# A two-block transformer on one core: 96 steps written out, weight parts kept in DRAM, and a rearranged first part

### Which function is being tuned?

```python
# x: (64 sequences, 64 tokens, 128), ctx_1024 likewise; all float32
x = x + _L0_xattn_ref(_layernorm(x), ctx, ctx, ...)     # gated mixing, 4 heads, once
x = x + _L0_ffn_ref(_layernorm(x), ...)                 # 6 layers:
    for i in range(DEPTH):                              # DEPTH = 6
        x = attn_layer(shift_tokens(x), Wqkv[i], ...) + x   # 16 heads of 64, window 32, l2norm and rotary on q, k
        x = ffn_layer(shift_tokens(x), ln_g[i], ..., W1[i], b1[i], W2[i], b2[i]) + x
    # attn_layer: qkv = x @ Wqkv;  q, k = rotary(l2norm(q) * qs), rotary(l2norm(k) * ksc)
    #             softmax(q k^T * 8, masked) @ v @ Wo
    # ffn_layer:  layernorm, a, gate = split(xn @ W1 + b1);  a * gelu(gate) @ W2 + b2
```

### What was edited?

All five engines' programs are written out: the loops over q and over layers become Python loops, so every wait has a constant count and every slice is static. The weight split of layers 1 to 5 moves to the layer before: in steps 4 to 9 ScalarE and GpSimd cut one 512-column part per step, both parts go to DRAM, and at the layer's end they come back by DMA straight into `w_hi` and `w_lo`. In the first part the two 128x512 products of `weight_rows` become 32 products of 64x64 per unit, `x_centre` goes from VectorE to GpSimd, the context means are taken later and in two pieces, the products for the biases come earlier, and there are more warming products. The tables of scales are stored once instead of twice.

```diff
+        w_cut = sb("w_cut", [128, 512], F32R)
+        w_parts = nc.dram_tensor("w_parts", (2, 6, 128, 512), F32, kind="Internal").ap()
...
-            with sp.Fori(0, DEPTH - 1) as L:
-                sp.wait_ge(whi_done, 6 * L + 6)
...
+            def put_parts(L):
+                for i in range(6):
+                    sl = slice(WCOL[i], WCOL[i] + 512)
+                    sp.wait_ge(hi_cut, 6 * L + i + 1)
+                    if L > 0:
+                        sp.wait_ge(w_in[i], 32 * L)
+                    sp.dma_start(w_parts[0, i], w_cut[:].bitcast(F32)).then_inc(hi_put, 16)
+                    sp.wait_ge(lo_cut, 6 * L + i + 1)
+                    sp.dma_start(w_parts[1, i], w_raw[:, sl]).then_inc(lo_put, 16)
...
+            def get_parts(L):
+                for u in range(6):
+                    sl = slice(WCOL[u], WCOL[u] + 512)
+                    sp.wait_ge(qkv_mm, 6 * NTILE * L + 6 * NTILE - 5 + u)
+                    sp.dma_start(w_hi[:, sl].bitcast(F32), w_parts[0, u]).then_inc(w_in[u], 16)
+                    sp.dma_start(w_lo[:, sl].bitcast(F32), w_parts[1, u]).then_inc(w_in[u], 16)
...
+            def cut_lo_at(q, L, cut):
+                if cut and FIRST_CUT <= q < FIRST_CUT + 6:
+                    i = q - FIRST_CUT
+                    sl = slice(WCOL[i], WCOL[i] + 512)
+                    pool.wait_ge(hi_cut, 6 * L + i + 1)
+                    gps.tensor_tensor(w_raw[:, sl], w_raw[:, sl], w_cut[:].bitcast(F32), ALU.subtract).then_inc(lo_cut, 1)
...
+            def cut_hi_at(q, L, cut):
...
+                    nc.scalar.copy(w_cut[:], w_raw[:, sl]).then_inc(hi_cut, 1)
...
-            for q in range(5):
-                step(q, q, 0)
-            with pe.Fori(5, NQUAD) as q:
-                step(q, q, 0)
-            with pe.Fori(1, DEPTH) as L:
+            for L in range(DEPTH):
                 for q in range(5):
                     step(NQUAD * L + q, q, L)
-                with pe.Fori(5, NQUAD) as q:
+                for q in range(5, NQUAD):
                     step(NQUAD * L + q, q, L)
...
                 if a == 0 and first:
-                    pe.wait_ge(whi_done, 6 * L + u + 1)
-                    pe.wait_ge(wlo_done, 6 * L + u + 1)
+                    if L == 0:
+                        pe.wait_ge(whi_done, u + 1)
+                        pe.wait_ge(wlo_done, u + 1)
+                    else:
+                        pe.wait_ge(w_in[u], 32 * L)
...
-                for h in range(2):
-                    chosen = ident[:, 64 * h + 8 * u:64 * h + 8 * u + 8].unsqueeze(2).broadcast_to([128, 8, 64])
-                    mm(TP[h][:, :], gro[:, 3, :], chosen, start=False, stop=True, skip_group_check=True)
                 for c in range(8):
                     for k in range(2):
                         for b in range(2):
                             r, o = 64 * k + 8 * u + c, c * 64
+                            mm(TP[k][HALVES[b], o:o + 64], gro[HALVES[k], 3, 64 * b:64 * b + 64],
+                               ident[HALVES[k], r:r + 1].broadcast_to([64, 64]), start=False, stop=True, skip_group_check=True)
...
-            bias_products(3, DEPTH)
+            warm(6)
             x1_transposes(UNITS - 1)
```

More of the change, by code:

```diff
@@ L35 @@
 NEWTON = 9
+FIRST_CUT = 4
 PAIRS = DEPTH * NQUAD
@@ L110, in transformer_program @@
         rot_base = sb("rot_base", [128, 4 * DH])
-        scales = sb("scales", [128, DEPTH, 4, DH])
+        scales = sb("scales", [128, DEPTH, 2, DH])
         tabs = sb("tabs", [128, 4 * DH])
@@ L176, in transformer_program @@
         x1_bank = [TP[0]] * 5 + [LAST_X1] * 3
-        shift_sums = SC[1][:, 448:448 + 6 * DEPTH]
+        shift_sums = QKV[1][:, 448:448 + 6 * DEPTH]
         xlT = [xT[:, u * 512:(u + 1) * 512] for u in range(UNITS)]
@@ L187, in transformer_program @@
         stat16 = [tiny[:, 536 + 16 * k:552 + 16 * k] for k in range(8)]
-        c_sum, c_mean, h_size, h_rate = stat16[0:2], stat16[2:4], stat16[4:6], stat16[6:8]
+        h_size, h_rate = stat16[4:6], stat16[6:8]
+        c_means = nwt[:].rearrange("p a n -> p (a n)")[:, 0:16 * UNITS]
         w1_all = [w1_raw[:]] + [flat_pt[:, 528 + 682 * k:528 + 682 * (k + 1)] for k in range(2)]
@@ L230, in transformer_program @@
         wlo_done, tabs_ready, vec_ready = sem("wlo_done"), sem("tabs_ready"), sem("vec_ready")
+        hi_cut, lo_cut, hi_put, lo_put = sem("hi_cut"), sem("lo_cut"), sem("hi_put"), sem("lo_put")
+        w_in = [sem(f"w_in{u}") for u in range(6)]
         ld_bias, bias_mm, gain_ready, w1_ready = sem("ld_bias"), sem("bias_mm"), sem("gain_ready"), sem("w1_ready")
@@ L243, in mid, with four @@
             return ap.unsqueeze(1).broadcast_to([ap.shape[0], n, ap.shape[1]])
+        def four(t):
+            return t[:].rearrange("p (k v n) -> p k v n", k=2, v=2)
         def g3(ap, n):
@@ L294, in local, with later @@
             return (q - d) % NQUAD if isinstance(q, int) else q - d
-        def chained(L):
-            return not isinstance(L, int) or L == DEPTH
+        def later(L):
+            return L > 0
         def free(eng, users):
@@ L331, in _ @@
                 rep = src.partition_broadcast(128)
-                sp.dma_start(scales[:, :, 2 * k, :], rep).then_inc(ld_tab, 16)
-                sp.dma_start(scales[:, :, 2 * k + 1, :], rep).then_inc(ld_tab, 16)
+                sp.dma_start(scales[:, :, k, :], rep).then_inc(ld_tab, 16)
             sp.dma_start(w_raw[:], wqkv[0]).then_inc(ld_wqkv, 16)
@@ L336, in _ @@
             sp.dma_start(w2_s[:], w2[0]).then_inc(ld_w2, 16)
-            with sp.Fori(0, DEPTH - 1) as L:
-                sp.wait_ge(whi_done, 6 * L + 6)
-                sp.wait_ge(wlo_done, 6 * L + 6)
-                sp.dma_start(w_raw[:], wqkv[bass.ds(L + 1, 1)].rearrange("o p n -> (o p) n")).then_inc(ld_wqkv, 16)
+            def put_parts(L):
[7 more added lines that the diff above has]
+                    sp.dma_start(w_parts[1, i], w_raw[:, sl]).then_inc(lo_put, 16)
+                sp.wait_ge(hi_put, 96 * L + 96)
+                sp.wait_ge(lo_put, 96 * L + 96)
@@ L343, in _, with next_layer @@
+            def get_parts(L):
[4 more added lines that the diff above has]
+                    sp.dma_start(w_lo[:, sl].bitcast(F32), w_parts[1, u]).then_inc(w_in[u], 16)
+            def next_layer(L):
                 sp.wait_ge(wo_mm, NQUAD * L + NQUAD)
-                sp.dma_start(wo_s[:], wo[bass.ds(L + 1, 1)].rearrange("o p k n -> (o p) k n")).then_inc(ld_wo, 16)
+                sp.dma_start(wo_s[:], wo[L + 1]).then_inc(ld_wo, 16)
@@ L346, in _ @@
                 sp.wait_ge(vec_ready, L + 1)
                 sp.wait_ge(w1_ready, L + 1)
-                sp.dma_start(w1_raw[:], w1[bass.ds(L + 1, 1)].rearrange("o p n -> (o p) n")).then_inc(ld_w1, 16)
+                sp.dma_start(w1_raw[:], w1[L + 1]).then_inc(ld_w1, 16)
                 sp.wait_ge(w2_mm, NQUAD * L + NQUAD)
-                sp.dma_start(w2_s[:], w2[bass.ds(L + 1, 1)].rearrange("o p k n -> (o p) k n")).then_inc(ld_w2, 16)
+                sp.dma_start(w2_s[:], w2[L + 1]).then_inc(ld_w2, 16)
@@ L351, in _ @@
+            sp.wait_ge(whi_done, 6)
+            sp.wait_ge(wlo_done, 6)
+            sp.dma_start(w_raw[:], wqkv[1]).then_inc(ld_wqkv, 16)
+            for L in range(DEPTH - 1):
+                put_parts(L)
+                if L < DEPTH - 2:
+                    sp.dma_start(w_raw[:], wqkv[L + 2]).then_inc(ld_wqkv, 16)
+                get_parts(L)
+                next_layer(L)
             ov = out.rearrange("(p t) d -> t p d", t=TOK)
@@ L370, in _, with x_centre @@
                               pattern=[[-1, 128]], channel_multiplier=1).then_inc(const_made, 1)
+            def x_centre(u):
+                if not unit(u):
+                    return
+                pool.wait_ge(x_meaned, u + 1)
+                since(pool, xt_mm, u - 1)
+                gps.tensor_tensor(g3(x_cent[u % 2], D), g3(xtok[:, tiles(u)], D), bc(x_mean[u % 2], D),
+                                  ALU.subtract).then_inc(x_centred, 1)
             def centre_values(u):
                 pool.wait_ge(c_meaned, u + 1)
-                gps.tensor_tensor(vst[:, 16 * u:16 * u + 16, 0:XD], g3(ctok[:, tiles(u)], XD), bc(c_mean[u % 2], XD),
+                gps.tensor_tensor(vst[:, 16 * u:16 * u + 16, 0:XD], g3(ctok[:, tiles(u)], XD), bc(c_means[:, 16 * u:16 * u + 16], XD),
                                   ALU.subtract).then_inc(c_centred, 1)
@@ L413, in normalise_x1, with split_lo @@
                                   ALU.mult).then_inc(y_normed, 1)
-            def split_lo(L, i):
-                pool.wait_ge(whi_done, 6 * L + i + 1)
+            def split_lo(i):
+                pool.wait_ge(whi_done, i + 1)
                 sl = slice(WCOL[i], WCOL[i] + 512)
@@ L463, in normalise, with step @@
                                   ALU.mult).then_inc(pn_ready, 1)
[L465 to L470, removed]
+            def cut_lo_at(q, L, cut):
[4 more added lines that the diff above has]
```

(152 more changed lines are left out.)

4 lines of the change are left out of this document (removed).

### What does the profiler show before the change?

How to read it: one execution, slowest core, us unless ns; L and a number is a source line. 1 busy time by engine, 2 the same in 40 slices (tenths; PEclk the granted TensorE clock), 3 DMA queues, 4 the chain that set the end, 5 groups by cost and what they waited for, 6 DMA issues and landing times.

```text
span 2904.3 us, 106555 instructions
## 1 busy us (share of the span) xinstructions
PE 2803.0 (97%) x38735; PEld 2284.4 (79%) x38735; DVE 2644.7 (91%) x3955; ACT 2307.3 (79%) x4230; POOL 2361.8 (81%) x2207
## 2 busy tenths in 40 slices
PE   7889999999999999999999999999999999999998
PEld 3668888788888878888878888878888877888886
DVE  5589999999999999999999999989999999999995
ACT  3467888878888878888788888878888888888885
POOL 2678888888888888888888888888888888888883
PEclk8799999999999999999999999999999999999999
DMA  4000000000000000000000000000000000000001
GB/s 134 24 2 2 0 0 0 0 14 27 1 0 0 0 14 27 1 0 0 0 2 21 20 0 0 0 1 14 27 1 0 0 1 14 5 1 0 0 0 30
DMA packets 21369, 27.88 MB, mean 10 GB/s; under 512 B 4896, under 2 KB 18208, under 8 KB 20384
## 3 DMA queue, kind: packets, MB, share of 16 engines
q1 hardware_dynamic: 21152, 24.99, 2.7%
HBM read 22.89 MB, written 2.10 MB: 9 GB/s over the span
## 4 chain that ended last, share of the span: by engine, by line
PE 88%; issue 4%; DVE 4%; ACT 2%; POOL 2%; POOLq 0%; DVEq 0%; ACTq 0%
PE o L808 11%; PE s L764 7%; PE o L795 7%; PE o L747 6%; PE p L747 5%; PE s L777 5%; PE p L837 5%; PE p L673 5%; PE p L674 4%; PE p L675 4%; PE p L850 4%; PE s L837 3%; PE o L673 2%; PE o L674 2%; PE o L675 2%
## 5 line engine op out<-in xcount | busy, mean ns | idle before, releaser
L444 POOL TENSOR_TENSOR arena<-arena 128x512 f32<-128x512 f32 x768 | 974.8, 1286 | 56.5 <-POOL xs_lo L432 43.6
L453 POOL TENSOR_TENSOR arena<-arena,rinv 128x512 f32<-128x512 f32 x768 | 777.8, 1044 | 188.9 <-DVE rinv L1532 188.9
L1467 DVE TENSOR_REDUCE ss<-sq 128x8 f32<-128x512 f32 x768 | 498.5, 669 | 0.5 <-ACT sq L1094 0.5
L462 POOL TENSOR_TENSOR es<-es,sinv 128x1024 f32<-128x1024 f32 x192 | 365.2, 1902 | 115.3 <-DVE sinv L1573 108.0
L1122 ACT ACTIVATE es<-es 128x1024 f32<-128x1024 f32 x192 | 203.5, 1060 | 247.5 <-DVE es L1556 242.3
L808 PE MATMUL o<-oT,wo_s 128*128 128x256 f32 x1536 | 357.1, 385 | 0.0
L1480 DVE TENSOR_TENSOR arena<-p,tabs 128x1024 f32<-128x1024 f32 x288 | 350.2, 1216 | 7.1 <-ACT sq L1094 6.1
L1480 DVE TENSOR_TENSOR arena<-o,tabs 128x1024 f32<-128x1024 f32 x288 | 350.5, 1217 | 2.8 <-ACT sq L1094 2.2
L808 PEld LDWEIGHTS o<-oT,wo_s 128*128 128x128 f32 x1536 | 284.0, 190 | 41.2
L1547 DVE TENSOR_REDUCE smax<-s 128x16 f32<-128x1024 f32 x192 | 229.5, 1196 | 75.1 <-PE s L764 75.0
L673 PE MATMUL p<-w_hi,xs_hi 128*128 128x512 f32 x576 | 289.5, 503 | 1.8 <-ACT vt L1103 1.0
(11 more groups left out here) (235 smaller groups left out, 6809.0 us busy)
## 6 DMA issues: line engine op xcount, KB each, us to landing
w_raw<-in_wqkv SPq DMA_DIRECT2D x6, 1536.0 KB, 6.9
wo_s<-in_wo SPq DMA_DIRECT2D x6, 512.0 KB, 3.7
out_x<-xtok SPq DMA_DIRECT2D x8, 256.0 KB, 2.5
w_raw<-in_w SPq DMA_DIRECT2D x6, 341.0 KB, 4.0
xtok<-in_x SPq DMA_DIRECT2D x3, 512.0 KB, 7.1
arena<-in_ctx SPq DMA_DIRECT2D x3, 512.0 KB, 7.2
w_s<-in_w SPq DMA_DIRECT2D x6, 192.0 KB, 3.5
oT<-in_w SPq DMA_DIRECT2D x3, 341.0 KB, 5.6
```

The costliest lines, as they stand in the source:

```text
L444: gps.tensor_tensor(total, cosine, sine[:, :, ::-1, :], ALU.add).then_inc(add_done, 1)
L453: gps.tensor_tensor(g3(ad[:, c, :], DH), g3(ad[:, c, :], DH), bc(rinv[:, 8 * c:8 * c + 8], DH), ALU.mult).then_inc(rv_done, 1)
L462: gps.tensor_tensor(g3(es[:, a, :], S), g3(es[:, a, :], S), bc(sinv[:, a, :], S), ALU.mult).then_inc(pn_ready, 1)
L1467: v.tensor_reduce(ss[:, 8 * c:8 * c + 8], g3(sq[:, u, :], DH), AX_X, ALU.add).then_inc(ss_red, 1)
```

### How long did it take before?

| | |
|---|---|
| median of 3 runs | 2908.06 us (2906.86 to 2908.68) |
| profiled execution, its own time | 2906.13 us |
| span of the profiled execution | 2904.3 us |
| TensorE (PE) busy | 2803.0 us, 97% |
| VectorE (DVE) busy | 2644.7 us, 91% |
| GpSimd (POOL) busy | 2361.8 us, 81% |
| ScalarE (ACT) busy | 2307.3 us, 79% |
| instructions of the span | 106555 |
| instruction queues (q8 and q14) | 2.23 MB and 0.66 MB |
| chain that ended last | PE 88%, issue 4%, DVE 4%, ACT 2%, POOL 2% |

### What was predicted before the run?

The prediction took TensorE to bound the steps. Gains of 50 (five later layers) + 4 (first layer) + 6 (end) + 12 (first part) = 72 us gave 2836 us, range 2805 to 2870 us.

### What happened to the run time?

Run time went up by 1.0%.

The kernel became slower: 2938.89 us (median of 4 runs, 2934.32 to 2940.01) against 2908.37 us for the kernel before on the same chip; the ratio is 1.0101, 95% interval 1.0083 to 1.0118. The profiled execution took 2940.01 us, its span 2938.2 us.

The account below looks back on a forecast made before the run.

Parts of the forecast that it names:

- The step that failed: Layers 1 to 5: weight splitting moves from each layer's opening into six middle steps of ScalarE and GpSimd, said to have slack.
- The steady steps and the openings: Loop turns and layer openings: 10 of 11.7 us gained in each of five later layers, 50 us.
- 4 expected: First layer: its 11 loop turns go away, about 4 us gained.
- The 0.4 us that I had read for a turn of the inner loop: Later layers: 11 loop turns of 0.4 us each, read from steps of 28.17 us rolled and 27.77 us written out.
- constant waits: All engines' programs: making waits constant was, by itself, priced at nothing on TensorE.
- The 7 us lost at an opening: Later layers, where the outer loop turns: some 7 us per layer not steady work, including TensorE's 3.8 us wait for VectorE.
- The 6 us at the end: Kernel's end, where loops are left: some 6 us gained.
- The first part: Before the layers' steady work: earlier bias products, extra warming products and a subtraction moved to GpSimd gain 12 us.
- The way to the other side that I named: Program fetching falls behind TensorE by 1.5 us per step: 96 steps lose 144 us, 2980 us; slower overall had chance 0.07.
- the second risk: At each layer: the copy of weight parts through DRAM could arrive late, though it starts half a step ahead; no size given.

### Why was the prediction wrong?

The prediction said 2836 us, faster; measured were 2938.89 us, 1.0% slower. The sum of its gains held, though not its parts; it left out the waits that the new work brings with it, and they cost 103 us.

**The step that failed** is the sentence that the splitting of the weights moves "into six middle steps of ScalarE and GpSimd, which have slack"; it priced that move at nothing. The slack was there: cutting one part adds 0.62 us to ScalarE and 1.28 us to GpSimd in a step, and with the same work and a second buffer for the cut part (the two-buffer kernel below) the kernel took 2835.85 us. What counts is where the work stands. ScalarE's cut was put ahead of the exponent and has one buffer, which GpSimd frees late in its own step; GpSimd's next softmax scaling needs that exponent: a ring. So in the changed kernel ScalarE stood 5.9 us at its cut in a typical cut step and GpSimd 3.3 us at its scaling, and the step took 30.65 us instead of 27.62. In four layers the second cut waited 9.5 us for a store that SyncE issued only after the next layer's loads, and that step took 36 us. Moving the cut behind the exponent, with nothing else changed, gave 2838.08 us. That is the main cause: 2938.89 - 2835.85 = 103 us lost in 25 cut steps, against some 71 us gained everywhere else. By the first layer, where no loads stood ahead of the store and the second cut's step took 31.78 us, I estimate the late store's share at some 17 us (36.0 against 31.78 us, four times); the rest is the ring.

**What a stall cost beyond itself.** Of 101.9 us that the 25 steps were longer than in the two-buffer kernel, TensorE was idle for 76.3; for 25.6 us it was busy longer with the same products. Part of that is the clock: behind its 5.9 us stall the granted clock stood at 0.50 for 6 us (1.2 GHz instead of 2.4), and TensorE's busy time in that step and the next was 30.13 and 29.32 us instead of the 28.05 of a cut step at full clock. Over all layers I estimate this at some 15 us: 2.1 and 1.3 us in each of four layers, and 1.3 in the first, whose second long step was also busy for 29.31 us. The prediction looked at the clock in the first part alone.

**Why busy shares misled.** ScalarE was 79% busy and GpSimd 81%, and I read that as room for two microseconds. The diff held what the shares cannot show: a wait of ScalarE on `lo_cut`, a count that GpSimd raises near its step's end, ahead of an exponent that GpSimd needs right afterwards. Followed round once, this closes.

**The steady steps and the openings: right in sum, in part for another reason.** I expected 60 us from the loop turns, the openings and the end. The two-buffer kernel, in which the ring is open, has 64 us: 7.5 from the first layer's first output product to the second's (4 expected), 50.7 in the next four layers, 5.9 from there to the end. The 0.4 us that I had read for a turn of the inner loop was right: a step cost 28.02 us in the loop and 27.62 written out in the first layer, 28.17 and 27.77 in the later ones. What I left out are 0.15 us that every step inside the outer loop cost, written out or not; without loops all steady steps take 27.62 us. Over 80 steps that is an estimated 12 us, for which I had no term, since I priced constant waits at nothing; whether counts kept in registers or addresses cost the 0.15 us, no run parts. The 7 us lost at an opening I had placed where the outer loop turns, without parting the turn from the split of the weights. The runs part them: in the kernel before the later openings took 33.5 to 34.3 us and the first, which has no outer turn, 31.97; written out with the split left at the opening it is 32.04, and with the split moved away 28.34. So the split was worth 3.7 us of an opening and the outer turn some 2 (the granted clock was 0.90 to 0.95 in the openings with an outer turn, 1.00 in the others), and moving the split gains 17.7 us in all. The 6 us at the end are not where I put them: from the last but one output product to the end both kernels take 41.7 us; the 5.9 us are the turns of the last layer.

**The first part: right direction, too large.** Expected were 12 us; the first output product came 4.7 us earlier in the changed kernel and 6.1, 6.4 and 8.0 us earlier in the three others, whose first parts are the same. The granted clock between 84 and 150 us rose from 0.74 to 0.82 in the changed kernel and to between 0.87 and 0.90 in the others. That the sum of the gains came out at 71 us against 72 is thus partly luck: this part gave about half, the openings and steps more than I had counted. Which of the first part's changes gave what was not tried.

**The way to the other side that I named** was fetching the written-out program. It fell: 6.3 MB of instructions instead of 2.9 went through the instruction queues, and steady steps without a cut took 27.62 us in every layer, with TensorE busy throughout. The loop turns of before did not pay for fetching either: in some eight turns between 760 and 990 us the DMA moved 0 GB/s, the last number of the line below, so nothing was fetched; each turn still cost 0.4 us.

```profile
760.00:990.00 230.00, 225.96 (x3096) 187.25 (x3093) 215.83 (x318) 187.43 (x339) 193.36 (x180) 1.00 0.00 0
```

The Trainium skill, "Runtime: NRT & Kernel Launch", section "Instruction fetch mechanics", says that an engine fetches its next instructions by itself while it executes, and that a taken branch stalls for a fetch when its target is not among the pages already loaded. The first agrees with the 27.62 us of the written-out steps; the second is not what made the turns dear, since they fetched nothing.

The trip of the weight parts through DRAM, the second risk, was not late where I had feared it: the opening step fell from 34.34 to 28.35 us. Late was the way out, the first part's store, for which ScalarE stood 9.5 us in each of four layers.

### What carries over to other kernels?

Before moving work into an engine's slack, write down for each new wait who raises its count and what stands behind the wait, on both engines; if the way round closes within one step, slack does not help. Put a wait for another engine's late result behind everything that this engine needs soon; a second buffer does the same where there is room for it, but the order alone gave all but 2 us of it. Give stores that something waits for a place ahead of loads that may stand waiting in the same program; that is read from the trace, where such a store was issued right after the load, and was not tried by itself. And reckon that a stall of the engine that bounds the kernel can cost more than its length: here the granted clock was 0.50 for 6 us behind a stall of 5.9 us.

The Trainium skill, "Trainium Kernel Development and Optimization", section "Best Practices", advises double-buffering to overlap DMA with compute. It would have avoided this loss: two buffers took the time from 2938.89 to 2835.85 us here, mostly by opening a ring between two engines.

### What did the runs show of the hardware?

A program of 96 written-out steps on five engines, with 39235 matmuls, was not held up by its fetching, and its steady steps repeat within 0.02 us. A turn of the inner loop cost 0.40 us of a step (28.17 us against 27.77), although TensorE was the bound, its own work was the same and nothing was fetched (0 GB/s from 760 to 990 us); a step inside the outer loop cost 0.15 us more than one outside all loops (27.77 against 27.62). Behind a stall of 5.9 us TensorE's granted clock was 0.50 for 6 us. Sixty stores and sixty loads of 256 KB beside the running layers cost the cut steps at most 0.16 us once a layer: in the two-buffer kernel one of them takes 27.78 us, where the kernel without these transfers has 27.62.
